# Attention with seven-product score blocks: the first two pairs reordered on all engines, and thirteen transposes of the identity ahead of the first weights

**Profiler page.** How to read it: one execution, slowest core, us unless ns; L and a number is a source line. 1 busy time by engine, 2 the same in 40 slices (tenths; PEclk the granted TensorE clock), 3 DMA queues, 4 the chain that set the end, 5 groups by cost and what they waited for, 6 DMA issues and landing times. The chain is left out here.

```text
span 1659.5 us, 31030 instructions
## 1 busy us (share of the span) xinstructions
PE 1615.3 (97%) x8198; PEld 811.3 (49%) x8198; DVE 1133.8 (68%) x2344; ACT 967.1 (58%) x1445; POOL 641.9 (39%) x635
## 2 busy tenths in 40 slices
PE   7778999999999999999999999999999999999998
PEld 4334444544544544554554554454454454455454
DVE  4667777667667667667666766766766766766664
ACT  4545665665665656656556556566566565665653
POOL 2242553434543433454433454443454343322120
PEclk9989999999999999999999999999999999999999
DMA  7445764465554564555545556446445455454543
GB/s 231 77 88 93 143 128 85 90 131 109 106 105 91 110 130 90 101 99 120 115 94 98 105 114 129 86 90 131 95 95 104 92 109 105 91 89 87 108 92 81
DMA packets 628258, 175.73 MB, mean 106 GB/s; under 512 B 604544, under 2 KB 627200, under 8 KB 628224
## 3 DMA queue, kind: packets, MB, share of 16 engines
q1 hardware_dynamic: 628224, 175.32, 52.8%
HBM read 16.91 MB, written 8.39 MB: 15 GB/s over the span
## 5 line engine op out<-in xcount | busy, mean ns | idle before, releaser
L437 PE MATMUL ps<-probs_t,x_nat 128*128 128x512 f16 x3072 | 714.7, 379 | 0.1
L387 PE MATMUL ps<-x_turn,q_t 128*128 (+1 forms) x2688 | 646.2, 380 | 11.3 <-DVE row_max L962 7.2
L717 ACT ACTIVATE wqk<-score,exp_bias,exp_scale 128x1024 f16<-128x1024 f32 x256 | 317.7, 1241 | 370.1 <-DVE exp_bias L990 363.8
L931 DVE TENSOR_TENSOR wqk<-score,wqk 128x1024 f16<-128x1024 f32 x256 | 319.6, 1248 | 293.9 <-ACT score L719 293.8
L437 PEld LDWEIGHTS ps<-probs_t,x_nat 128*128 (+1 forms) x3072 | 300.8, 98 | 349.9 <-issue 1.4
L387 PEld LDWEIGHTS ps<-x_turn,q_t 128*128 128x128 f16 x2688 | 261.6, 98 | 320.2 <-issue 12.0
L711 ACT ACTIVATE wqk<-ps 128x512 f32<-128x512 f32 x384 | 226.1, 589 | 274.5 <-PE ps L387 274.2
L1167 POOL TENSOR_TENSOR q_s<-q_s 128x256 f32<-128x256 f32 x63 | 50.1, 795 | 859.2 <-ACT q_s L698 859.1
L719 ACT ACTIVATE score<-score,exp_bias,exp_scale 128x1024 f32<-128x1024 f32 x256 | 315.4, 1232 | 0.0
L962 DVE CUSTOM_DVE_ANT_0 score<-wqk,ps,row_max 128x512 f32<-128x512 f32 x256 | 190.7, 745 | 49.1 <-PE ps L387 24.9
L962 DVE CUSTOM_DVE_ANT_0 score<-wqk,ps 128x512 f32<-128x512 f32 x256 | 175.3, 685 | 71.4 <-ACT wqk L711 31.0
(11 more groups left out here) (99 smaller groups left out, 735.9 us busy)
## 6 DMA issues: line engine op xcount, KB each, us to landing
probs_t<-wqk SPq DMA_TRANSPOSE x512, 3.2
x_res<-in_x_dram SPq DMA_DIRECT2D x7, 1024.0 KB, 5.6
out_dram<-x_res SPq DMA_DIRECT2D x7, 1024.0 KB, 4.6
wqk<-in_L_conv_W_qkv_dram SPq DMA_DIRECT2D x4, 512.0 KB, 7.5
wo<-in_x_dram SPq DMA_DIRECT2D x2, 1024.0 KB, 5.7
wv<-in_x_dram SPq DMA_DIRECT2D x2, 1024.0 KB, 6.0
x_res<-in_x_dram SPq DMA_DIRECT2D x2, 512.0 KB, 5.7
wv<-in_L_conv_W_qkv_dram SPq DMA_DIRECT2D x2, 512.0 KB, 5.1
```

The source lines that it names most:

```text
L387: mm = pe.matmul(ps[:, bank, :], q_t[:, half, l, left, u * P:(u + 1) * P], x_blocks(k, g, r, n, c), start=(begin and (l, r) == (0, 0)), st ...
L437: mm = pe.matmul(ps[:, Y_BANK + c, :], lhs, probs_t[:, half_of, r, j, :], start=(j == 0 and (l, r) == (0, 0)), stop=(j == JT - 1 and (l, r ...
L717: act.activation(probs_n[:, row, 0, :], score[:, row, :], ACT.Exp, bias=exp_bias[:, row:row + 1], scale=exp_scale[:, half:half + 1]).then_ ...
L931: dve.tensor_tensor(probs_n[:, row, 1, :], score[:, row, :], probs_n[:, row, 0, :], ALU.subtract).then_inc(probs_split, 1)
```

**Old kernel.**

| | before |
|---|---|
| time, median of 3 | 1661.91 us (1661.19 to 1662.98) |
| the profiled execution's own time | 1661.33 us |
| its span | 1659.5 us |
| TensorE busy | 1615.3 us, 97% of the span |
| VectorE busy | 1133.8 us, 68% |
| ScalarE busy | 967.1 us, 58% |
| GpSimd busy | 641.9 us, 39% |
| granted TensorE clock, mean | 0.993 |

**Computes.**

```python
xf = x.reshape(B, -1, C)                      # B=8, N=1024 tokens, C=256, float32
qkv = jnp.einsum('bnc,cd->bnd', xf, W_qkv)    # W_qkv: 256 x 3072, four heads
qkv = qkv.reshape(B, -1, h, 3 * C)
q, k, v = jnp.split(qkv, 3, axis=-1)
atten = jnp.einsum('bihd,bjhd->bijh', q, k) * C ** (-0.5)
atten = jax.nn.softmax(atten, axis=2)
res = jnp.einsum('bijh,bjhd->bihd', atten, v).reshape(B, -1, h * C)
res = jnp.einsum('bnd,dc->bnc', res, W_out) + b_out
return res + xf                               # back in x's shape
```

**Change tried.** The arithmetic is the same. Thirteen transposes of the identity into bank 3, which is not in use yet, are issued while TensorE would wait for the first weights. In the first two pairs steps move on every engine: the first query matmuls go to banks 0 and 3 and no longer wait for `xt_split`; the maxima of A and their scale (`scale(2, ...)`) are taken one unit earlier, those of M (`m_max`) spread over two units, and their columns are turned in the next pair behind the weighted sums; the second half's query matmuls of head 1 stand ahead of product "6" instead of behind "4"; two M products move behind them; ScalarE's keeps and DVE's splits of A and M follow; the maxima of the later images are taken in other units; GpSimd makes one more set of query sums before it prepares image 1, and that image's first DMA transposes move one pair on.

```diff
+FIRST_BANKS = (0, 3)
@@ SyncE: turn_pair
-                    turn_quarter(k, i, par)
+                    if first and k == 1:
+                        turn_quarter(0, 0, par)
+                    else:
+                        turn_quarter(k, i, par)
...
-                if prep and early:
+                if first and k == 1:
                     turn_quarter(k, i, par)
@@ TensorE: ahead of the units
             pe.wait_ge(const_ready, 3)
+            for i in range(13):
+                pe.transpose(ps[:, 3, 0:P], ident[:], ident[:])
             pe.wait_ge(w_in[0], 16)
...
             a_product(0, 0)
+            turn_column(0, 6)
+            turn_column(1, 7)
             pe.wait_ge(w_in[1], 16)
             turn_weights(1, 1, 0)
             turn_weights(2, 1, 1)
-            turn_column(0, 6)
-            turn_column(1, 7)
...
             pe.wait_ge(a_split, 1)
             pe.wait_ge(x_first[0], 32)
-            pe.wait_ge(xt_split, 4)
-            q_bank(0, 0, 0)
-            q_bank(0, 0, 1)
+            q_bank(0, 0, 0, FIRST_BANKS[0])
+            pe.wait_ge(a_kept, 1)
+            q_bank(0, 0, 1, FIRST_BANKS[1])
             pe.wait_ge(w_kept_act, 5)
-            pe.wait_ge(a_kept, 1)
-            a_product(3, 2)
+            a_product(1, 2)
@@ TensorE: unit
                 if first:
+                    pe.wait_ge(xt_split, 4)
                     pe.wait_ge(w_in[3], 16)
...
                 if not later and half and u == 0:
-                    pe.wait_ge(wv_kept, HEADS)
-                    m_product(5, 2)
+                    pe.wait_ge(m_kept, 1)
+                    pe.wait_ge(ao_scale_ready, 1)
+                    pe.wait_ge(a_split, 2)
+                    q_bank(1, 0, 0, Q_BANK)
+                    q_bank(1, 0, 1, Q_BANK + 1)
+                if first_image and k == 1 and not half and u == 0:
+                    pe.wait_ge(q_copied, 6)
+                    turn_column(3, Q_BANK)
+                    turn_column(4, Q_BANK + 1)
...
                     pe.wait_ge(q_copied, 4)
+                    turn_column(2, Q_BANK + 1)
                     m_product(6, 0)
                 if not later and half and u == 0:
-                    pe.wait_ge(ao_scale_ready, 1)
-                    m_product(4, 3)
+                    m_product(4, 2)
...
-                if u == 0 and not (last and half):
+                if not later and half and u == 0:
+                    pe.wait_ge(m_kept, 2)
+                    m_product(5, 3)
+                elif u == 0 and not (last and half):
...
                 if not later and not half and u == 1:
-                    m_product(7, 1)
-                    turn_column(2, 4)
-                if not later and half and u == 1:
-                    pe.wait_ge(q_copied, 6)
-                    turn_column(3, Q_BANK)
-                    turn_column(4, Q_BANK + 1)
+                    m_product(5, 1)
@@ VectorE: unit (at is (pair, half, unit) in the first image)
+                    if at == (1, 0, 1):
+                        m_part(0)
+                        a_part(2)
                     probs_part(n - 1, 0)
                     probs_part(n - 1, 1)
...
                 join_11(n)
-                if not later and not half and u == 1:
+                if at == (0, 0, 0):
                     a_max(1)
                     a_max(2)
-                    link(a_max(3))
-                    link(dve.tensor_reduce(col(AO0), head_max[:, 1:HEADS], AX.X, ALU.max))
-                    spread_max(2, AO0)
-                if not later and half and u == 0:
-                    scale(2, AO0, 4, TOP).then_inc(ao_scale_ready, 1)
+                if at == (0, 0, 1):
+                    scale(2, AO0, Q_BANK + 1, TOP).then_inc(ao_scale_ready, 1)
...
-                    a_part(1)
+                if at == (1, 0, 0):
+                    scale(3, M0, Q_BANK, TOP).then_inc(m_scale_ready, 1)
+                    link(scale(4, XS0, Q_BANK + 1, X_TOP))
...
-                if not later and half and u == 1:
-                    for i in range(HEADS):
-                        ins = m_max(i)
-                    link(ins)
-                    link(dve.tensor_reduce(col(M0), head_max[:], AX.X, ALU.max))
-                    spread_max(3, M0)
-                    spread_max(4, XS0)
                 join_22(n)
                 join_21(n)
...
+                if at == (0, 0, 0):
+                    link(a_max(3))
+                    link(dve.tensor_reduce(col(AO0), head_max[:, 1:HEADS], AX.X, ALU.max))
+                    spread_max(2, AO0)
+                if at == (0, 0, 1):
+                    a_part(1)
+                if at == (0, 1, 0):
+                    m_max(0)
+                    m_max(1)
...
+                if at == (0, 1, 1):
+                    m_max(2)
+                    link(m_max(3))
+                    link(dve.tensor_reduce(col(M0), head_max[:], AX.X, ALU.max))
+                    spread_max(3, M0)
+                    spread_max(4, XS0)
@@ ScalarE: unit, (0, 1, 0) is the second half of pair 0
                 if not later and half and u == 0:
-                    a_part(1)
-                    keep_m(1, 7)
-                    keep_m(2, 5)
+                    keep_m(1, 5)
...
                 if not later and half and u == 0:
-                    keep_m(3, 4)
+                    q_copy(f + 1, 0, Q_BANK)
+                    q_copy(f + 1, 1, Q_BANK + 1)
+                    keep_m(2, 4)
...
+                if not later and not half and u == 1:
+                    a_part(1)
+                if not later and half and u == 0:
+                    keep_m(3, 5)
                 exps(n, half, u, 0)
@@ GpSimd
             q_sums(1, 1)
             q_sums(2, 0)
+            q_sums(3, 1)
...
             prepare(0, 1, False)
-            for k in range(1, HEADS):
+            q_sums(4, 0)
+            prepare(1, 1, False)
+            for k in range(2, HEADS):
                 pair(k, 1, False)
```

More of the change, by code:

```diff
@@ L390, in score_product, with q_bank @@
                 mm.then_inc(product_made, 1)
-            def q_bank(k, half, c2):
+            def q_bank(k, half, c2, bank):
                 head = (k % HEADS) * (CT * C)
@@ L401, in q_bank @@
                             "p a n q -> p (a n) q")
[L402 removed]
+                        mm = pe.matmul(ps[:, bank, :].rearrange("p (n q) -> p n q", n=2), lhs, rhs,
                                        start=first, stop=(c == CT - 1 and (l, r) == (1, 0)))
@@ L527, in unit @@
                 if not later and half and u == 0:
-                    pe.wait_ge(wv_kept, HEADS)
-                    m_product(5, 2)
+                    pe.wait_ge(m_kept, 1)
[7 more added lines that the diff above has]
+                    turn_column(4, Q_BANK + 1)
+                if first_image and k == HEADS - 1 and half and u == 1:
+                    pe.wait_ge(q_copied, 2 * (f + 1) + 2)
+                    turn_column(5, Q_BANK + 1)
                 pe.wait_ge(copied, 3 * n + COPY["u1"])
@@ L536, in unit @@
                     pe.wait_ge(summed, 4 * (n - 1) + SUM["12"])
+                if first:
+                    pe.wait_ge(a_kept, 2)
                 score_product(k, half, u, "5", B_BANK, S1, (1, 0, 0), True)
@@ L547, in unit @@
                     pe.wait_ge(q_copied, 2 * (2 * PAIRS) if last and half else 2 * (f + 1) + 2)
-                    if first_image and k == HEADS - 1 and half:
-                        turn_column(5, Q_BANK + 1)
                     out_bank(k - 1, 0)
@@ L560, in unit @@
                     pe.wait_ge(q_copied, 4)
+                    turn_column(2, Q_BANK + 1)
                     m_product(6, 0)
                 if not later and half and u == 0:
-                    pe.wait_ge(ao_scale_ready, 1)
-                    m_product(4, 3)
+                    m_product(4, 2)
                 pe.wait_ge(copied, 3 * n + COPY["u2"])
                 score_product(k, half, u, "7", U_BANK, S3, (1, 1, 0), False)
-                if first:
-                    pe.wait_ge(a_kept, 2)
-                else:
+                if not first:
                     pe.wait_ge(summed, 4 * (n - 1) + SUM["21"])
                 score_product(k, half, u, "4", D_BANK, A22, (1, 1, 1), True)
-                if u == 0 and not (last and half):
+                if not later and half and u == 0:
+                    pe.wait_ge(m_kept, 2)
+                    m_product(5, 3)
+                elif u == 0 and not (last and half):
                     if later:
@@ L580, in unit @@
                         pe.wait_ge(wv_kept, 2)
-                    if not later and half:
-                        pe.wait_ge(m_kept, 2)
                     if first_image and half and k < HEADS - 1:
@@ L590, in unit @@
                         pe.wait_ge(x_landed, 32 * (k - 1))
-                    q_bank(k + half, 1 - half, 0)
-                    q_bank(k + half, 1 - half, 1)
+                    q_bank(k + half, 1 - half, 0, Q_BANK)
```

(97 more changed lines are left out.)

7 lines of the change are left out of this document (2 added, 5 removed).

**Predicted.** TensorE was taken to bound the kernel, busy throughout the window from 160 us. Start 3, waits 14 and slow work 6 made 23 us; less 4 us for new waits, 19 us gained: 1643 us, range 1635 to 1653 us.

**Effect.** The edit saved 1.0% of the run time.

The changed kernel takes 1645.99 us (median of four runs, 1643.65 to 1647.38) against 1662.45 us before: 16.5 us less, a ratio of 0.9899 with a 95% interval of 0.9882 to 0.9917. The forecast was 1643 us. The interval leaves room for a gain of 13.8 to 19.6 us, so the 2.5 us between the gain and the 19 us that were forecast are not clear of noise.

A forecast was written before the change was run, and what follows sets the result against it.

The forecast's parts named there:

- The start: Kernel start: thirteen identity transposes during the weights wait, 1 us; dropped wait for the last x_turn block, 2 us; together 3 us.
- The middle: Three TensorE waits for scales end, 14.1 us together, and slow work behind them speeds up, 6 us.
- the sum: Gains from start, ended waits and slow work behind them, 3 + 14 + 6 = 23 us, before the give-back.
- The premise that a closed gap reaches the end one for one: Gaps closed ahead of 160 us count fully, since the loop behind has no slack on TensorE to swallow them.
- The give-back of 4 us: Deduction of 4 us for new short waits, as VectorE still does all this work, now between joins.
- The way to the other side: VectorE's joins delayed by moved reads, inverses and matmuls; same gaps elsewhere plus one more, 1667 us; slower given 0.04.

**Why the prediction was right, and which term was too small.**

The forecast was a gain of 19 us (1643 us, 1635 to 1653), and the gain is 16.5 us (1645.99 us), with 13.8 to 19.6 us as its interval, so the 2.5 us that are missing are not clear of noise. Point by point:

**The main cause.** In the kernel before, TensorE stood still three times in the first 103 us for a scale, 4.03, 5.21 and 4.87 us, and the matmuls behind ran at the low clock. The change takes the scales where TensorE has other work, and of the three waits 0.42 us is left. It also reorders GpSimd and SyncE so that the next half's query sums and the DMA transposes no longer queue behind the preparation of image 1. The full gain needs both. With the old order of GpSimd and SyncE alone put back, the changed kernel took 1656.70 us, only 5.3 us under the kernel before: 11.2 of the 16.5 us are lost, most of them in one wait of 10.38 us. With nothing but that order changed, the kernel before took 1657.94 us, 4.1 us less. With M's and image 1's scale chain alone put back, the changed kernel took 1650.81 us, and its gain fell from 16.5 to 10.8 us. The start alone, on the kernel before, gave 3.0 us (1658.62 us). These do not add up to a sum, since each part's worth depends on the others. The earlier scale of A with the query matmuls ahead of it was not run by itself, and only the timelines give its place: TensorE's lead grows from 3.0 to 9.5 us in that unit. GpSimd's order and SyncE's were not run apart either.

**The start: 3 us forecast, 3.0 us measured, and the split fits too.** One microsecond was put down to the thirteen transposes of the identity and two to a dropped wait for the last x_turn block. The transposes took 3.04 us, were done before the weights came, and brought the first product from 3.75 to 1.97 us. Without them VectorE waits 1.13 us for that product, with them not at all, and the first scores start 1.0 us earlier (25.83 against 26.86 us). The rest of the start's order gives 2.6 us (29.50 to 26.86 us): the query matmuls start 0.5 us earlier and run 1.5 us shorter, at the high clock now that TensorE does not stand 3.81 us ahead of them, and the wait for VectorE's first split of the queries is 0.6 us shorter. In the whole time the 1.0 us of the transposes cannot be seen: the changed kernel without them took 1645.27 us, with them 1645.99 us. The eight transposes of the weights behind them still ran slowly (1.87 us), and the clock had fallen again by the second product (3.49 us in place of 1.89).

**The middle: three waits of 14.1 us and 6 us of slow work.** Both sizes were right. 13.7 of the 14.1 us of waits are gone, and the work behind them takes 1.7, 2.2 and 2.2 us less. That the work behind a gap pays for the clock was tested by filling the gaps with transposes of the identity: the product behind the first gap took 1.99 us and not 3.56. Behind the last of the three waits TensorE is 20.7 us ahead, against 23 us in the sum, since new waits of 0.40, 1.11 and 1.47 us in the fourth unit of pair 0 had cost 3.0 us. That the lead then rises to 22.1 us comes from something the sum did not hold, the shorter waits of pair 1 under the new order of the queues.

**The premise that a closed gap reaches the end one for one** was wrong, and this is the step the forecast did not see. It was argued from the full window behind 160 us, but the lead is lost ahead of it. Filling the gaps on the kernel before gave 0.0 us (1661.55 against 1661.57 us), though TensorE was 1.6 us ahead at 106 us. Pair 1 was held by two chains from image 1's preparation on GpSimd: one over GpSimd's query sums to VectorE's split and join, one over SyncE's queue, which waited 14.6 us for the preparation, to the DMA transposes and ScalarE's exponentials. In that run the second chain did not move with TensorE. With GpSimd and SyncE in the new order a longer fill gave 3.4 us (1654.54 against 1657.94 us), and TensorE's lead of 4.7 us was kept to the end. The forecast read only TensorE's waits, of which these chains showed 1.63, 0.88 and 1.70 us, and gave the reordered queues no term. That the number came out in spite of it is in part luck: the change had the new queues as well, and with the old ones it was worth 5.3 us. The Trainium skill, "TensorE: Matmul & The Clock Gate", in its section on the array's architecture, says that the queues of ScalarE, VectorE and GpSimd are strict first-in first-out. The trace of the changed kernel with the old queues agrees, with GpSimd's sums starting at 105.3 us behind the preparation although their input was there at 93.2 us.

**The give-back of 4 us** for new short waits was the term that was too small. In the profiles the lead ends 2.3 us below the 23 us of the sum behind the last of the three waits. It falls by another 5.0 us from the third unit of pair 1 (22.1 us) to the end of pair 2 (17.1 us). These 7.3 us are set off in part by 2.0 us that the forecast did not count, 1.4 us in pair 1 and 0.6 us behind pair 2, and 17.7 us of span are left. The single steps are profiles of one execution each, and the clock alone can shift them: behind the same wait of 2.98 us, nine score matmuls took 2.12 us in one kernel's profile and 3.80 us in another's. The largest single loss, 3 us, is in the fourth unit of pair 1. There, in its work on the third, VectorE has the split of M (0.81 us), that of A's last head (1.21 us) and two image maxima (2.33 us) in one row ahead of the join that TensorE waits for, 3.58 us, and the matmuls behind run at the low clock (the granted clock averages 0.66 from 120 to 130 us). VectorE's timeline of the changed kernel:

```profile
119.21 0.81 DVE L899 SCALAR_TENSOR_TENSOR m_w<-wv,cols,m_w 128x512 f16<-128x512 f32 x1 [3.51 <-ACT m_w L692]
...
119.94 1.21 DVE L891 SCALAR_TENSOR_TENSOR a_w<-wqk,cols,a_w 128x512 f16<-128x512 f32 x1
...
121.07 2.33 DVE L871 TENSOR_REDUCE half_max<-x_res 128x1 f32<-128x1024 f32 x2
...
123.33 0.73 DVE L985 CUSTOM_DVE_ANT_0 score<-wqk,ps,row_max 128x512 f32<-128x512 f32 x1
```

With the two maxima taken later the wait fell to 1.33 us and the clock stayed up, but two other waits of 0.75 and 2.52 us came up. The rest, 0.97 and 0.95 us in pair 2, are waits behind VectorE's split of the queries, which itself waits for GpSimd's cast.

**The way to the other side** was that moved reads and splits would make the same gaps elsewhere. It happened in part, as the 2.98 and 3.58 us show, and with the queues in the old order it happened in full, as one wait of 10.38 us (the changed kernel with the old order, 1656.70 us); even then the kernel was 5.3 us faster than the kernel before.

**What to carry to other kernels.**

Before a closed gap is counted as gained, follow the engines that run behind it in order, those with little busy time too: here the lists of GpSimd, busy 39% of the span, and of SyncE held pair 1 back, and what a first fill of the gaps won for TensorE was lost until both were reordered. When work is moved off one unit, add up what the fast engine must do ahead of its next join in each unit it goes to, since 4.35 us of small steps in one place made a wait of 3.58 us and a clock drop. Filling a gap with idle matmuls is worth something only where the time behind it is bound by TensorE; ahead of the first weights it brought 1.0 us at the first scores, and nothing that the whole time could show.

**What the runs showed of the hardware.**

Transposes of the identity keep TensorE's clock up as other matmuls do: behind 4.97 us of them and 0.88 us of idle time, the twelve query matmuls took 2.76 us, and with a gap of 4.39 us in their place 5.28 us. Behind a shorter fill, with 2.63 us of idle time left, they took 4.45 us, nearly the 4.98 us of the kernel before. The length of a wait alone does not tell what follows: behind 2.98 us of idle time nine score matmuls took 2.12 us in the changed kernel and 3.80 us in the one with the image maxima taken later. At the high clock forty-four transposes took 4.97 us, 0.113 us each; the thirteen at the start took 0.23 us each. The Trainium skill, "TensorE: Matmul & The Clock Gate", says in its part on the clock gate that the low clock is the default state and activity lifts it; the start agrees, where the eight transposes after a 5.18 us wait took 1.94 us and the product behind them 3.63 us.
